# The second graph convolution: adjacency tiles requested a stage ahead, no zero products, sums handed on bank by bank

## What was changed

The four tile buffers move out of `gin_up` to the layer, and `mix_and_down` requests the first four tiles into them; its buffers `att` and `base` go from three to two and `X1` takes the place of `XN`. In `gin_up` the first and last real products carry the start and stop flags, the tile loop is written out, each bank is handed to ScalarE by itself, transposes and reductions follow bank by bank, the nine constants are loaded there, and VectorE adds the constant rows to all of `X1` and `X` in ten operations. `gin_up_tail` loses the loads, the base sums of GpSimd and their buffers.

```diff
-        att = [m.sb(f"att{i}", (ROWS, 2, C)) for i in range(3)]
+        att = [m.sb(f"att{i}", (ROWS, 2, C)) for i in range(2)]
...
-        base, row, zr = ([m.sb(f"{n}{i}", (ROWS, 2, C)) for i in range(3)] for n in ("base", "row", "zr"))
+        base = [m.sb(f"base{i}", (ROWS, 2, C)) for i in range(2)]
+        row, zr = ([m.sb(f"{n}{i}", (ROWS, 2, C)) for i in range(3)] for n in ("row", "zr"))
...
+        @block.sync
+        def _(sp):
+            for i in range(4):
+                rows_dma(sp, K.adj_in[i], K.adj_t[i:i + 1].rearrange("t p n -> (t p) n"), first_in[i])
+            for i in range(4):
+                sp.wait_ge(first_in[i], 32 + START)
...
             def heads(s):
                 t, n = tiles(s)
                 dve.wait_ge(att_done, s + 1 + START)
-                if s >= 3:
-                    dve.wait_ge(z1_done, s - 2 + START)
+                if s >= 2:
+                    dve.wait_ge(z1_done, s - 1 + START)
...
             def direction(s):
                 t, n = tiles(s)
-                if s >= 3:
-                    pool.wait_ge(row_done, s - 2 + START)
-                p.tensor_tensor(base[s % 3][:, 0:n, :], K.XN[:, t:t + n, :], wide(3, s), ALU.add).then_inc(base_done, 1)
+                if s >= 2:
+                    pool.wait_ge(row_done, s - 1 + START)
+                p.tensor_tensor(base[s % 2][:, 0:n, :], K.XN[:, t:t + n, :], wide(3, s), ALU.add).then_inc(base_done, 1)
...
+class GinUp:
+
+
+    LOADS = 9
+
+    def __init__(self, nc, stack, D):
+        def sb(name, shape):
+            return stack.enter_context(nc.sbuf_tensor("gu_" + name, list(shape), F32))
+
+        self.D = D
+        self.w2, self.eps1 = sb("w2", (64, C)), sb("eps1", (ROWS, 1))
+        self.narrow, self.wide = sb("narrow", (ROWS, 2, 64)), sb("wide", (ROWS, 2, C))
+        self.extra = sb("extra", (ROWS, 3, C))
+
+    def load(self, sp, sem):
+        D, g = self.D, "L0_gnn_"
+        sp.dma_start(self.extra[:, 0, :], D[g + "dir_emb"][1].partition_broadcast(ROWS)).then_inc(sem, 16)
+        sp.dma_start(self.extra[:, 1, :], D[g + "ln1_b"].partition_broadcast(ROWS)).then_inc(sem, 16)
...
+        sp.dma_start(self.wide[:, 1, :], D[g + "ln2_b"].partition_broadcast(ROWS)).then_inc(sem, 16)
+
+
 def gin_up(nc, K):
 
 
     cuts = [(a, min(a + 500, NODES)) for a in range(0, NODES, 500)]
+    W = K.gu
     with ExitStack() as st:
         m = Memory(nc, st, "up")
-        adj_t = [m.sb(f"adj_t{i}", (ROWS, NODES), BF16) for i in range(4)]
+        adj_t = K.adj_in
         agg_t = m.sb("agg_t", (128, NODES))
         ps = [m.ps(f"ps{i}") for i in range(7)]
-        arrived = [m.sem(f"in{i}") for i in range(4)]
-        used, summed, moved, turned = m.sem("used"), m.sem("summed"), m.sem("moved"), m.sem("turned")
+        arrived = [m.sem(f"in{i}", start=START + 32) for i in range(4)]
+        used, summed, moved, turned, w_in = (m.sem(n) for n in ("used", "summed", "moved", "turned", "w_in"))
         block = m.block()
 
         @block.sync
         def _(sp):
-            load_tiles(sp, adj_t, K.adj_t, arrived, used)
+            W.load(sp, w_in)
+            load_tiles(sp, adj_t, K.adj_t, arrived, used, loaded=True)
+            sp.wait_ge(w_in, W.LOADS * 16 + START)
 
         @block.tensor
         def _(pe):
-            for i, (a, z) in enumerate(cuts):
-                zero_bank(nc, K, ps[i], z - a, start=True)
-
-            def tile(t, b, i):
-                pe.wait_ge(arrived[b], (i + 1) * 32 + START)
+            def tile(t):
+                pe.wait_ge(arrived[t % 4], (t // 4 + 1) * 32 + START)
                 for half in range(2):
                     for n, (a, z) in enumerate(cuts):
                         last = nc.tensor.matmul(ps[n][:, 0:z - a], K.Yp[:, t, half * 128:half * 128 + 128],
-                                                adj_t[b][:, a:z], start=False, stop=False)
-                last.then_inc(used, 1)
-            four_by_four(pe, tile)
-            for i, (a, z) in enumerate(cuts):
-                last = zero_bank(nc, K, ps[i], z - a, start=False)
-            last.then_inc(summed, 1)
-            pe.wait_ge(moved, len(cuts) + START)
+                                                adj_t[t % 4][:, a:z], start=(t == 0 and half == 0),
+                                                stop=(t == TILES - 1 and half == 1))
+                        if t == TILES - 1 and half == 1:
+                            last.then_inc(summed, 1)
+                if t < TILES - 1:
+                    last.then_inc(used, 1)
+
             for t in range(TILES):
+                tile(t)
+            for t in range(TILES):
+                pe.wait_ge(moved, ((t + 1) * ROWS + 499) // 500 + START)
                 last = nc.tensor.transpose(ps[t // 4][0:ROWS, (t % 4) * 128:(t % 4) * 128 + 128],
                                            agg_t[:, t * ROWS:(t + 1) * ROWS], K.ident_f[:])
-            last.then_inc(turned, 1)
+                if t % 4 == 3 or t == TILES - 1:
+                    last.then_inc(turned, 1)
 
         @block.scalar
         def _(act):
-            act.wait_ge(summed, 1 + START)
             for i, (a, z) in enumerate(cuts):
+                act.wait_ge(summed, i + 1 + START)
                 nc.scalar.activation(agg_t[:, a:z], ps[i][:, 0:z - a], ACT.Copy).then_inc(moved, 1)
 
         @block.vector
         def _(dve):
-            dve.wait_ge(turned, 1 + START)
+            v = nc.vector
+            dve.wait_ge(w_in, W.LOADS * 16 + START)
+            v.tensor_scalar(W.eps1[:], W.eps1[:], 1.0, None, ALU.add)
+            v.tensor_tensor(W.extra[:, 0, :], W.extra[:, 0, :], W.extra[:, 1, :], ALU.add)
+            dve.drain()
+            for g in range(GROUPS):
+                tiles = slice(g * GROUP, (g + 1) * GROUP)
+                for dst, n in ((K.X1, 0), (K.X, 2)):
+                    v.tensor_tensor(dst[:, tiles, :], dst[:, tiles, :],
+                                    W.extra[:, n, :].unsqueeze(1).broadcast_to([ROWS, GROUP, C]), ALU.add)
             for i in range(7):
                 n = min(4, TILES - 4 * i)
-                nc.vector.tensor_reduce(K.AGG[:, 4 * i:4 * i + n, :],
-                                        ps[i][0:ROWS, 0:n * 128].rearrange("p (t i f) -> p t f i", i=2, f=64),
-                                        AX.X, ALU.add)
+                dve.wait_ge(turned, i + 1 + START)
+                v.tensor_reduce(K.AGG[:, 4 * i:4 * i + n, :],
+                                ps[i][0:ROWS, 0:n * 128].rearrange("p (t i f) -> p t f i", i=2, f=64),
+                                AX.X, ALU.add)
 
 
 def gin_up_tail(nc, K, D):
...
-        @block.gpsimd
-        def _(pool):
-            pool.wait_ge(joined, 1 + START)
-
-            def tile(g, b, i):
-                tiles = bass.ds(g * GROUP, GROUP)
-                pool.wait_ge(o_used, (g if b == 0 else g - 1) * 3 + START)
-                nc.gpsimd.tensor_tensor(base_d[b][:], K.X1[:, tiles, :],
-                                        direction[:].unsqueeze(1).broadcast_to([ROWS, GROUP, C]),
-                                        ALU.add).then_inc(base_ready, 1)
-
-            two_by_two(pool, GROUPS, tile)
-
-        @block.sync
-        def _(sp):
-            g = "L0_gnn_"
-            sp.dma_start(w2[:], D[g + "W2_up"]).then_inc(w_in, 16)
...
-            sp.wait_ge(w_in, loads * 16 + START)
...
-            dve.wait_ge(w_in, loads * 16 + START)
-            v.tensor_scalar(eps1[:], eps1[:], 1.0, None, ALU.add)
-            v.tensor_tensor(direction[:], direction[:], extra[:, 0, :], ALU.add).then_inc(joined, 1)
-            v.tensor_tensor(wide[:, 1, :], wide[:, 1, :], extra[:, 1, :], ALU.add)
-            dve.drain()
...
-                dve.wait_ge(base_ready, g + 1 + START)
                 for k, (lo, hi) in enumerate(PAIRS):
                     dve.wait_ge(o_done, g * 3 + k + 1 + START)
                     v.tensor_tensor(row[:, lo:hi, :],
                                     ps_o[k % 2][0:ROWS, 0:(hi - lo) * C].rearrange("p (u c) -> p u c", c=C),
-                                    base_d[b][:, lo:hi, :], ALU.add).then_inc(o_used, 1)
+                                    K.X1[:, bass.ds(g * GROUP + lo, hi - lo), :], ALU.add).then_inc(o_used, 1)
...
-            pe.wait_ge(w_in, loads * 16 + START)
...
+            K.gu = GinUp(nc, layer, D)
             build_adjacency(nc, K, D)
-            K.X1 = sb(layer, "X1", (ROWS, TILES, C))
+            K.X1 = K.XN
+            K.adj_in = [sb(layer, f"adj_in{i}", (ROWS, NODES), BF16) for i in range(4)]
             mix_and_down(nc, K, D)
             gin_up(nc, K)
```

More of the change, by code:

```diff
@@ L485, in mix_and_down @@
                                               for n in ("var_ready", "rstd_ready", "shift_ready"))
+        first_in = [m.sem(f"first_in{i}") for i in range(4)]
         block = m.block()
@@ L531, in heads @@
                 for u in range(n):
```

(58 more changed lines are left out.)

## The computation

```python
def gin_conv(x, src, dst, eps, W1, ln_g, ln_b, W2):
    agg = segment_sum(x[src], dst, num_segments=n)
    h = (1.0 + eps) * x + agg
    h = relu(layer_norm(h @ W1, ln_g, ln_b))
    return h @ W2

h = gin_conv(x, src, dst, eps_down, W1_down, lng_down, lnb_down, W2_down)
x = layer_norm(relu(h + x + dir_emb[0]), ln1_g, ln1_b)
h = gin_conv(x, dst, src, eps_up, W1_up, lng_up, lnb_up, W2_up)     # this one
x = layer_norm(relu(h + x + dir_emb[1]), ln2_g, ln2_b)
...
```

## Where the time went without the edit

| what | value |
|---|---|
| median of three runs | 2660.68 us |
| the profiled execution, and its span | 2661.84 us, 2660.1 us |
| busy over the whole span: TensorE products, VectorE, ScalarE, GpSimd | 2101.0, 1544.3, 952.5, 426.6 us |
| first and last start of a tile product (line 1253, x350) | 675.3, 751.1 us |
| wait of TensorE for tiles during the products | 4.4 us in nine waits |
| granted TensorE clock: 664.4 to 675.3, 675.3 to 680, 680 to 700, 700 to 756 | 0.50, 0.50, 0.98, 1.00 |
| data moved: 680 to 700, 700 to 720, 720 to 740 | 243, 258, 254 GB/s |
| line 1353 (VectorE, hid), second instance, no GpSimd work beside it | 0.55 us |
| line 1366 (VectorE), the last use of the base sums; line 1315 (GpSimd), a base sum, mean | 0.42 to 0.69 us; 3.09 us |
| a base sum of GpSimd beside line 1370 in the fourth group | from 855.38, 2.88 us long |
| GpSimd beside line 1370 in the first group, at 802.57 | nothing |

### Its profile

How to read it: one execution, slowest core, us unless ns; L and a number is a source line. 1 busy time by engine, 2 the same in 40 slices (tenths; PEclk the granted TensorE clock), 3 DMA queues, 4 the chain that set the end, 5 groups by cost and what they waited for, 6 DMA issues and landing times. The chain is left out here.

```text
span 2660.1 us, 43432 instructions
## 1 busy us (share of the span) xinstructions
PE 2101.0 (79%) x12700; PEld 1688.1 (63%) x12700; DVE 1544.3 (58%) x4190; ACT 952.5 (36%) x1814; POOL 426.6 (16%) x483
## 2 busy tenths in 40 slices
PE   7758888788943258996397799769999965999992
PEld 4446666566422247885255677548888865999992
DVE  3489999688028772221576322249999855444443
ACT  4435555356000114664152000026666530333330
POOL 0000100366001004442000000000000001333330
PEclk9989999788875558998698999889999965999996
DMA  2023333100920321221400333202222061522115
GB/s 61 17 71 117 122 125 128 37 1 1 242 63 0 105 90 52 67 65 53 97 0 6 85 94 85 66 24 59 59 59 59 12 198 57 184 72 71 47 43 155
DMA packets 90751, 196.29 MB, mean 74 GB/s; under 512 B 13993, under 2 KB 56484, under 8 KB 90670
## 3 DMA queue, kind: packets, MB, share of 16 engines
q1 hardware_dynamic: 75880, 160.70, 21.1%
q0 software_dynamic: 11520, 31.47, 3.8%
q10 hardware_dynamic: 3270, 3.20, 0.4%
HBM read 130.94 MB, written 64.39 MB: 73 GB/s over the span
## 5 line engine op out<-in xcount | busy, mean ns | idle before, releaser
L1842 PEld LDWEIGHTS experts_ps_h<-experts_xt,experts_up 128*128 128x128 f32 x2944 | 347.2, 194 | 28.8 <-issue 24.5
L1842 PE MATMUL experts_ps_h<-experts_xt,experts_up 128*128 128x128 f32 x2944 | 356.6, 278 | 5.0 <-ACT experts_xt L1876 2.9
L2491 PE MATMUL gat_ps_o<-Y,gat_prob_t 125*125 125x256 f32 x1250 | 274.3, 379 | 0.0
L1933 DVE COPY experts_up<-up 128x1024 f32 (+1 forms) x184 | 122.0, 692 | 243.7 <-ACT experts_hid L1886 156.9
L2491 PEld LDWEIGHTS gat_ps_o<-Y,gat_prob_t 125*125 125x125 f32 x1250 | 233.1, 188 | 33.8
L1141 PE MATMUL adj_ps_w<-adj_one_k,adj_one_s 128*125 128x500 bf16 x1000 | 178.0, 304 | 81.9 <-DVE adj_one_k L1072 58.6
L1854 PE MATMUL experts_ps_o<-experts_down,experts_hid 128*128 128x256 f32 x960 | 226.8, 379 | 0.3 <-issue 0.3
L2171 PE MATMUL gcn_ps_a<-Yp,gcn_adj 125*125 125x512 bf16 x625 | 205.3, 382 | 20.9 <-DMA gcn_adj<-adjacency 11.1
L1901 ACT ACTIVATE experts_down<-down 128x1024 f32 (+1 forms) x120 | 138.8, 1157 | 138.7 <-DVE experts_out L1950 76.1
L1854 PEld LDWEIGHTS experts_ps_o<-experts_down,experts_hid 128*128 128x128 f32 x960 | 173.1, 190 | 19.3 <-issue 0.5
L1141 PEld LDWEIGHTS adj_ps_w<-adj_one_k,adj_one_s 128*125 128x125 bf16 x1000 | 98.1, 137 | 131.8 <-DVE adj_one_k L1072 58.5
(11 more groups left out here) (359 smaller groups left out, 3914.6 us busy)
## 6 DMA issues: line engine op xcount, KB each, us to landing
adjacency<-adj_tile SPq DMA_DIRECT2D x25, 683.6 KB
adjacency_t<-adj_tile_t SPq DMA_DIRECT2D x25, 683.6 KB
up_adj_t<-adjacency_t SPq DMA_DIRECT2D x25, 683.6 KB
gcn_adj<-adjacency SPq DMA_DIRECT2D x25, 683.6 KB
cnt<-adjacency_t SPq DMA_DIRECT2D x25, 683.6 KB
up<-in_L_ffn_w SPq DMA_DIRECT2D x32, 512.0 KB
combine_got<-pair SPq DMA_DIRECT2D x20, 560.0 KB
down<-in_L_ffn_w SPq DMA_DIRECT2D x16, 512.0 KB
```

Source lines behind the costliest of these rows:

```text
L1842: last = nc.tensor.matmul(ps[:, h * 128:(h + 1) * 128], w[:, k * H + h * 128:k * H + (h + 1) * 128], xt[b][:, k, :], start=(k == 0), stop= ...
L1933: last = nc.vector.tensor_copy(ups[r % 2][n][:], X.ups[n][:, bass.ds(place, 1), :].rearrange("p e w -> p (e w)"))
L2491: last = nc.tensor.matmul(ps_o[b][0:ROWS, 0:C], prob_t[:, s * ROWS:(s + 1) * ROWS], K.Y[:, s, :], start=(s == 0), stop=(s == TILES - 1))
```

## Measured

Change in run time: -1.5%.

The changed kernel takes 2621.43 us, the median of four runs (2615.87 to 2631.86), against 2664.48 us (2659.4 to 2670.97) for the kernel before in the same comparison: a ratio of 0.9846 with a 95% interval of 0.9823 to 0.9869, or 43 us less. The profiled execution took 2620.11 us, 41.7 us less than the profiled one of before.

What follows compares the result with a forecast made beforehand. The second convolution was taken as bound by one thing at a time, in series. Terms 10.7 + 12.5 + 12.7 + 11 = 46.9 us, less 4, gave 2660.7 - 43 = 2617.7 us; 8 in 10 between 2607 and 2630.

Steps and rivals of the forecast that it cites:

- The opening: Start of the second convolution: early tiles replace 10.75 us of opening zero products, moving the whole product stretch ahead by 10.7 us.
- 4 us taken back: Whole change: 4 us deducted for nine small loads sharing the tile queue at 250 GB/s and two-deep buffers upstream.
- keeps its length: Tile products of the second convolution: the stretch moves ahead by 10.7 us with its length unchanged.
- The close: Closing zero products to last reduction: 19.0 us shrink to about 6.5 without zeros and with bank-by-bank hand-offs, gaining 12.5 us.
- The constants: Start of the tail: with nine constant loads made earlier, VectorE starts some 2 us after the last reduction, gaining 12.7 us.
- The last stage: Tail: five GpSimd base sums slowing VectorE cost about 11 us; all go, replaced by ten VectorE additions in idle time.
- What the forecast feared: Products and stage before: code fetches and two-deep buffers losing over 50 us, giving about 2669 us; slower 0.015.
- the fetching of their code: Products written out 25 times: their code is fetched through DMA engines filled by tile loads; no separate size.
- The two-deep buffers: Stage before the second convolution: stalls on two buffers instead of three; may cost a little, within the 4 us.

## Review

### Why the prediction was right in its total, and where its terms were off

**The main cause.** The kernel got 43 us faster (2621.43 us against 2664.48, ratio 0.9846, interval 0.9823 to 0.9869) because four pieces of serial work or waiting around the tile products left the path that sets the end. In the profiles: 14.6 us in the close of the convolution (from the last tile product to the last reduction), 13.0 us of waiting for constants, 8.6 us in the last stage (`gin_up_tail`), and 7.7 us from the last VectorE operation of the stage before to the end of the last tile product (88.4 to 80.6 us). These are 43.8 us; the stage before came out 1.8 us longer in that profile. The forecast was 2618 us with a range of 2607 to 2630. That it came so close is in part luck: the last stage was put 2.4 us too high and the close 2.1 us too low.

**The opening: forecast 10.7 us, with 4 us taken back over the whole change; 7.7 us net.** The forecast let the whole stretch of products move ahead by the length of the zero products and keep its length. The start did move, by 10.6 us, but the stretch grew from 76.1 to 78.9 us, with 7.0 us of TensorE's waits for tiles in it against 4.4. (In two other kernels with the same opening it took 80.6 and 81.2 us; over the three profiles the net gain was 5.4 to 7.7 us.) The step that was mis-sized is "keeps its length", which the 4 us taken back for small loads and buffers covered only as a lump. With the nine constants also requested a stage ahead the stretch was 75.7 us and the kernel took 2618.15 us. The constants together hold 752 KB, about what a tile holds (763 KB, the 782 thousand bytes of a tile in units of 1024), but the last landed only shortly before 677.83, and the product of the fifth tile, requested behind them at 671.65, started 9.4 us later. The Trainium skill, "DMA: Bandwidth & Descriptors", section "Queues, rings and completion order", says that each DMA engine takes a ring's descriptors in order; the fifth tile's late landing agrees with that. It is not the whole loss: with the opening zeros put back the constants had landed 5 us before the fifth tile was requested, and from that request to the end of the products still passed 75.4 us, against 70.1 to 70.8 in the three kernels that request no constants in this stage (73.4 in the changed kernel). Why the later tiles come more slowly there stays open.

**What bought the opening.** It needs both parts, the four tiles requested a stage earlier and the missing zeros. With the constants out of the way, dropping the opening zeros (and writing out the tile loop) took the end of the products from 88.4 to 83.3 us after the last VectorE operation of the stage before, and requesting four tiles early took it on to 77.3. With early tiles but with the zeros put back it was 92.5 us, and the kernel took 2630.08 us. The fifth tile is requested only after the first has been used, so zeros in front of the first product also hold back the queue: that request came 17.2 us after the last VectorE operation of the stage before, against 17.9 before the change. The early tiles alone thus brought that request forward by only 0.7 us, and the 4.2 us by which the products ended later than before the change go with the constants, behind which the later tiles came more slowly.

**The close: forecast 12.5 us, measured 14.6.** The mechanism was right. The forecast kept the old 5.6 us of transposes; they take 2.9 us now. With the closing zeros gone but one hand-off at each step the close took 10.2 us, the transposes 2.99 us at a granted clock of 1.00, and the kernel 2626.66 us. So of the 14.6 us the hand-offs bank by bank give 5.8 (10.2 to 4.4), and dropping the zeros 8.8 (19.0 to 10.2): their own 6.2 us, and 2.6 us because the transposes no longer run at the half clock.

**The constants: forecast 12.7 us, measured 13.0.** The first VectorE operation of the last stage starts 1.79 us after the last reduction, against 14.7 us before. No experiment moved this wait back; it is read from the two traces, in which the loads are gone from the last stage.

**The last stage: forecast 11 us, measured 8.6.** The mechanism was right: with GpSimd's five base sums put back in place of VectorE's five early additions to `X1` the stage went from 85.7 back to 94.4 us, and the kernel took 2627.6 us. The term was over-sized because it charged 2.2 us for each of five sums, from single operations lengthened by 2.6 and 2.7 us; they cost 1.7 each. The sums come as two pairs and a single one, and a pair does not cost twice a single one. These are the two pairs in the kernel before:

```profile
784.98 5.96 POOL L1315 TENSOR_TENSOR gin_up_base_d<-X,gin_up_direction 125x1280 f32<-125x1280 f32 x2 [123.21 <-DVE gin_up_direction L1346]
785.02 3.18 DVE L1353 SCALAR_TENSOR_TENSOR gin_up_hid<-Y,gin_up_eps,AGG 125x320 f32<-125x320 f32 x1
...
789.61 1.36 DVE L106 TENSOR_SCALAR gin_up_var_eps<-gin_up_mv 125x5 f32<-125x5 f32 x1
...
819.30 6.32 POOL L1315 TENSOR_TENSOR gin_up_base_d<-X,gin_up_direction 125x1280 f32<-125x1280 f32 x2 [28.36 <-DVE gin_up_row L1366]
...
822.43 0.38 DVE L106 TENSOR_SCALAR gin_up_var_eps<-gin_up_mv 125x5 f32<-125x5 f32 x1
822.73 4.76 DVE L113 SCALAR_TENSOR_TENSOR gin_up_row<-gin_up_row,gin_up_mv,gin_up_wide 125x256 f32<-125x256 f32 x5
```

Beside the first pair VectorE loses 2.6 us in line 1353 (3.18 against 0.55) and 1.2 in line 106 (1.36 against 0.17), 3.8 us in all; beside the second 0.2 us in line 106 and 2.7 us in line 113 (4.76 us for five operations against 2.06), 2.9 in all. The Trainium skill, "SBUF — State Buffer", section "Who interferes with whom", describes a port pair that VectorE and GpSimd share as an exclusive lock, so that the later one waits for the whole operation of the other. The rows agree: one operation of 0.83 us was stretched to 3.55 when a sum of 2.88 us ran beside it, while the four others of its kind kept their 0.83 us.

**What the forecast feared.** The written-out products were not slowed by the fetching of their code: with the constants out of the way, 101 of them ran on without a wait. The two-deep buffers of the stage before have no visible cost: that stage took 173.9 to 177.8 us over the six kernels tried that had them, 176.5 in the changed kernel, and 174.7 with three; two of the six took 173.9. The 1.8 us in the table is thus no effect that these profiles can show.

### What to carry to other kernels

When a load moves earlier, ask what stands in front of the next one: here nine small loads, no more bytes than one tile, gave back at least 3.3 us of the opening's gain, in part by holding up the next tile and in part by a slower stream of tiles behind them. Two things that hide each other, like zero products and the landing of the first tile, have to go together; here, with the constants out of the way, dropping the zeros alone gave 5.1 of 11.1 us, while early tiles behind zeros brought the next request forward by only 0.7 us. Filler work on TensorE is priced with what it does to the operations behind it, and GpSimd work beside VectorE by pairs and by what it meets, not by its count.

### What the runs showed of the hardware that was not expected

- TensorE's granted clock fell from 0.99 to 0.50 while it was busy without a gap on products of one row of zeros, and stayed at 0.50 to 0.52 through the idle time and the transposes. With these products left out, an idle gap of 3.24 us did not lower it; in the kernel that requested its tiles at the start of the stage, ahead of the constants, it fell from 1.00 to 0.50 in a gap of 6.00 us. The opening zeros never raised it (0.50 over their 10.75 us), while with tile products from 666.11 on it was 0.90 between 669.0 and 671.6 in the changed kernel. The views of stretches, first of the kernel before, then of the one with one hand-off (stretch, length, busy us and count of PE, PEld, DVE, ACT and POOL, granted clock, DMA share, GB/s):

```profile
751.30:756.00 4.70, 4.70 (x12) 2.11 (x12) 0.00 (x0) 0.00 (x0) 0.00 (x0) 0.99 0.00 0
756.00:760.70 4.70, 1.49 (x4) 0.67 (x2) 0.00 (x0) 3.15 (x7) 0.00 (x0) 0.50 0.00 0
760.70:766.40 5.70, 5.62 (x25) 5.40 (x25) 0.00 (x1) 0.00 (x0) 0.00 (x0) 0.52 0.00 0
```

```profile
748.80:752.10 3.30, 0.07 (x2) 0.00 (x0) 0.00 (x0) 3.15 (x7) 0.00 (x0) 1.00 0.00 0
752.10:755.10 3.00, 2.98 (x25) 2.80 (x25) 0.00 (x0) 0.00 (x0) 0.00 (x0) 1.00 0.00 0
```

- With four tiles of 763 KB requested just before, SyncE took up to 4.23 us to issue one small load, and 13.1 us for the nine (up to 4.69 and 14.0 us in the kernel that requests tiles and constants a stage ahead). With no tile under way the nine took 5.5 us in the kernel before, 0.34 to 1.04 us each, and 5.2 us in the changed one, the last of them 1.56. A small load can thus cost its issuer, and the requests behind it, more than its bytes suggest.
